# Scan inputs made by TensorE in the last steps of a selective-scan kernel

## The chip, the cores and the metric

One Trainium2 chip. The kernel runs on all 8 cores; each core takes 2 of the 16 images and shares nothing with the others. The metric is the device time in microseconds (us) of the slowest core. Engines in the text: TensorE (PE, and PEld for its weight loads), VectorE (DVE), ScalarE (ACT), GpSimd (POOL), and SyncE (SP), which only issues DMAs. Everything is float32 except the one-row bias matmuls.

## The reference, cut to what matters

```python
# x: (16, 128, 64, 64); D_INNER 256, D_STATE 16, DT_RANK 16, K = 2 directions
h  = silu(dwconv3x3(conv1x1(x, fc1)))
xi, z = split(conv1x1(h, in_proj)); xi = silu(xi)          # 256 channels each
# for each direction k (tokens forward, tokens backward), L = 4096 tokens:
dt, B, C = split(x_proj[k] @ xi)                           # 16 + 16 + 16 rows
dt = softplus(dt_proj[k] @ dt + dt_b)
def step(hs, inp):                                         # for every token
    dA = exp(dt_t[..., None] * A[None])
    hs = hs * dA + (dt_t * x_t)[..., None] * B_t[:, :, None, :]
    y_t = einsum('bkcn,bkn->bkc', hs, C_t)
y = ys[:, 0] + ys[:, 1, :, ::-1]  (+ D * xs)
out = fc2(ln(out_proj(ln(y) * silu(z)))) + x
```

For every token, channel c and state n there is one recurrence `h = h * exp(dt[c] * A[c, n]) + dt[c] * x[c] * B[n]`. Below, "the decay" is the exponential, u is the term `dt * x * B[n]`, and `hc = h * C[n]` is what is summed over the 16 states into y.

## The kernel before, in words

The tokens of one image and direction go in 8 windows of 512 (WIN). One window in one direction is a *step*: 2 images x 2 directions x 8 windows = 32 steps, s = 0 to 31. Channels lie on 128 partitions in two halves, a = 1 and a = 0, half 1 first. Within a step the 16 states n = 0 to 15 are the slots of a hand-written order: every engine has its own program `step(st)` that loops over n, and semaphores tie them.

For one state the engines do this:

- VectorE, *plain state*: `make_u` (line 1276) multiplies `dtx_bank` (dt*x, in PSUM) by the row B[n] into `u_bank`, once for each half; then `scan` (line 1283), once for each half, writes h from the decay in SBUF and u in PSUM.
- VectorE, *exchanged state* (`is_swapped`, four a step): no `make_u`. GpSimd makes u for both halves in SBUF in the place of the decay (line 1382), ScalarE writes the two decays into `u_bank` (`swapped_decays`, line 1023) once the scan before has freed each half, and the scan takes its two operands the other way round.
- ScalarE makes the decays of the plain states two states ahead (line 1003) and saves the last column of h every second state (`keep_carry`, line 1017).
- GpSimd: hc for both halves (line 1395) after h.
- TensorE: `add_y`, 8 transposes of hc into `y_bank` (line 578), LAG = 3 states behind.

h, hc and the decays stand in rings of RING = 4 states: scan n waits for hc of n-4, hc of n waits for the sum of n-4. `u_bank` is two PSUM banks, one for each half, for all states.

Around this each step prepares the next one: `low_ranks` (TensorE), `copy_low` (ScalarE), B and C rows through DRAM and back on all partitions, `dt_proj`, `dt_linear` and `dt_softplus`, `dt_sum` and `dt_times_x` (GpSimd, lines 1367 and 1377), `fill_dtx`. Steps up to s = 20 also compute convolution and input projection of a later piece of the image (`UNITS[s]`). Steps 21 to 31 have no such piece ("alone"); step 21 still ends the last one's projection. Where the direction is backward (k = 1: steps 8 to 15 and 24 to 31) a finished window is post-processed in two stages over two steps: the first norm (`post1`: statistics on VectorE, root on GpSimd, `normalize` on ScalarE, `turn1` on TensorE) and, a step later, `post2` (`out_proj`, second norm, `turn2`, then `add_x` and `fc2`, lines 693 and 698, in TensorE's slot 12). Of the alone steps 25 to 31 have post1, 26 to 31 have post2.

## Time and profile before

| | us |
|---|---|
| median of 3 runs (1873.23 to 1878.48) | 1876.08 |
| the profiled execution | 1880.91 |
| its span on the slowest core (core 4) | 1879.1 |
| spans of the other cores | 1864.1 to 1873.6 |

| engine | busy, share of the span |
|---|---|
| VectorE | 92% |
| GpSimd | 90% |
| TensorE (matmul) | 80% |
| ScalarE | 69% |

The profile is read as one execution of the program on core 4. A window of it is named by its start and end in us from the first instruction. Step s is taken from the first scan of step s to the first scan of step s+1: step 21 begins at 1234.5, 22 at 1287.2, 24 at 1391.5, 25 at 1443.9, 28 at 1609.7, 31 at 1779.0, and the last scan ends at 1833.5.

### The profile page before, as it was taken

The numbers are of one execution on the slowest core, as the hardware profiler recorded it, in microseconds if no ns is written. First come the engines' busy times: TensorE is split into PE (matmuls) and PEld (weight loads), VectorE is DVE, ScalarE is ACT, GpSimd is POOL, SyncE is SP. The second block draws the span as 40 slices with busy tenths as digits, with TensorE's granted clock in tenths as the row PEclk, the third lists the DMA queues.
The fourth block names the chain that finished last, engine by engine and source line by source line (L and its number), as shares of the span: only waits on it lengthen the run. The fifth ranks groups of instructions, "written<-read, shape, count | busy, mean of one in ns | idle before, by whom it ended". The sixth has DMA issues, their size and how long they took to land.

```text
span 1879.1 us, 22740 instructions; the slowest of 8 cores (1864.1 to 1879.1 us)
## 1 busy us (share of the span) xinstructions
PE 1494.7 (80%) x7012; PEld 1128.9 (60%) x7012; DVE 1732.5 (92%) x2088; ACT 1297.0 (69%) x2191; POOL 1693.6 (90%) x854
## 2 busy tenths in 40 slices
PE   5999998888888998898877887776665777776675
PEld 4777776666666766676655665554444555454553
DVE  1769999999989999999999999999999999999991
ACT  1777878777667787877787767665555676666653
POOL 0378889999989999999999999999999999999992
PEclk9788779987677777778989877865666577877776
DMA  3656554666555555556556555554545455545431
GB/s 79 189 164 178 168 172 165 211 190 198 186 185 182 176 200 174 188 176 201 187 191 207 192 182 186 193 193 159 169 174 182 170 177 173 188 174 182 171 135 33
DMA packets 111646, 328.90 MB, mean 175 GB/s; under 512 B 44982, under 2 KB 62608, under 8 KB 78756
## 3 DMA queue, kind: packets, MB, share of 16 engines
q10 hardware_dynamic: 38912, 270.55, 41.9%
q1 hardware_dynamic: 72612, 56.90, 10.8%
q8 instruction: 55, 0.90, 0.2%
q14 instruction: 67, 0.55, 0.1%
HBM read 304.35 MB, written 23.07 MB: 174 GB/s over the span
## 4 chain that ended last, share of the span: by engine, by line
POOL 31%; issue 18%; PE 4%; ACT 2%; DMA 0%; DVE 0%; POOLq 0%; SPq 0%; ACTq 0%; DVEq 0%
POOL hc L1395 19%; POOL decay L1382 7%; POOL dt L1367 2%; PE y_bank L578 2%; POOL dtx L1377 1%; POOL rstd L1349 1%; POOL gated L1360 1%; DMA dt_b<-in_dt_b 0%; PE pre_bank L588 0%; PE pre_bank L612 0%; ACT o L1071 0%; ACT yt L1071 0%; DVE h L1283 0%; ACT decay L1003 0%; PE u_bank L675 0%
## 5 line engine op out<-in xcount | busy, mean ns | idle before, releaser
L1395 POOL TENSOR_TENSOR hc<-h,bc_rows 128x1024 f32<-128x1024 f32 x512 | 1201.6, 2360 | 139.8 <-DVE h L1283 116.6
L578 PE MATMUL y_bank<-ident,hc 128*128 128x128 f32 x4096 | 685.2, 325 | 230.5 <-POOL hc L1395 209.7
L1283 DVE TENSOR_TENSOR_SCAN h<-decay,carry,u_bank 128x512 f32<-128x512 f32 x684 | 836.1, 1266 | 12.1 <-ACT carry L1017 12.1
L578 PEld LDWEIGHTS y_bank<-ident,hc 128*128 128x128 f32 x4096 | 580.6, 168 | 409.1 <-POOL hc L1395 306.7
L1003 ACT ACTIVATE decay<-dt,A 128x512 f32<-128x512 f32 x788 | 521.3, 713 | 76.8 <-DVE h L1283 55.5
L1276 DVE TENSOR_TENSOR u_bank<-dtx_bank,bc_rows 128x512 f32<-128x512 f32 x788 | 502.0, 684 | 7.8 <-ACT dtx_bank L977 7.8
L1382 POOL TENSOR_TENSOR decay<-dtx,bc_rows 128x1024 f32<-128x1024 f32 x118 | 278.9, 2363 | 5.5 <-DMA bc_rows<-bc_scratch 5.5
L1283 DVE TENSOR_TENSOR_SCAN h<-u_bank,carry,decay 128x512 f32<-128x512 f32 x212 | 258.7, 1263 | 16.8 <-issue 14.7
L1023 ACT ACTIVATE u_bank<-dt,A 128x512 f32<-128x512 f32 x236 | 161.4, 689 | 142.3 <-DVE h L1283 141.2
L588 PE MATMUL post_bank<-x_halo,conv_w 128*128 128x256 f32 x504 | 139.3, 429 | 12.8 <-ACT xi L917 10.2
L588 PE MATMUL pre_bank<-x_halo,conv_w 128*128 128x256 f32 x504 | 140.8, 427 | 0.0
L1283 DVE TENSOR_TENSOR_SCAN h<-decay,u_bank 128x512 f32<-128x512 f32 x104 | 120.7, 1202 | 6.6 <-ACT carry L1017 6.0
L588 PEld LDWEIGHTS post_bank<-x_halo,conv_w 128*128 128x128 f32 x504 | 104.8, 218 | 29.4 <-issue 14.4
L612 PE MATMUL pre_bank<-xi,low_w 128*48 128x512 f32 x128 | 90.5, 848 | 39.4 <-ACT xi_out L917 15.1
L588 PEld LDWEIGHTS pre_bank<-x_halo,conv_w 128*128 128x128 f32 x504 | 104.1, 218 | 14.8
L985 ACT ACTIVATE dt_exp<-pre_bank,dt_b 128x512 f32<-128x512 f32 x63 | 43.3, 687 | 73.9 <-PE pre_bank L622 73.6
L622 PE MATMUL pre_bank<-low_rows,dt_w 16*128 16x512 f32 x126 | 89.9, 800 | 1.7 <-ACT dt_lin L986 1.4
L1377 POOL TENSOR_TENSOR dtx<-dt,xi 128x512 f32<-128x512 f32 x62 | 79.3, 1278 | 0.0
L1367 POOL TENSOR_TENSOR dt<-dt_exp,dt_lin 128x512 f32<-128x512 f32 x62 | 79.2, 1277 | 0.0
L675 PE MATMUL post_bank<-out_w,gated 128*128 128x256 f32 x232 | 73.8, 453 | 2.8 <-ACT o L1049 2.8
L977 ACT COPY dtx_bank<-dtx 128x512 f32<-128x512 f32 x64 | 36.4, 588 | 47.2 <-DVE u_bank L1276 28.5
L612 PEld LDWEIGHTS pre_bank<-xi,low_w 128*48 128x48 f32 x128 | 17.4, 160 | 81.0 <-issue 45.6
(153 smaller groups left out, 1522.3 us busy)
## 6 DMA issues: line engine op xcount, KB each, us to landing
bc_rows<-bc_scratch ACTq DMA_DIRECT2D x256, 1024.0 KB, 5.3
xi<-xi_scratch SPq DMA_DIRECT2D x24, 512.0 KB, 6.1
...
```

The costliest lines, as they stand in the source:

```text
L578: return mm(out, in_, ident[:, :], is_transpose=True, start=start, stop=True, skip_group_check=True)
L588: last = mm(out, conv_w[:, tap, a * P:(a + 1) * P], x_halo[par][:, dy:dy + ROWS, dx:dx + W], start=(tap == 0), stop=False)
L612: last = mm(pre_bank[0:LOW, :], low_w[:, c, :], xi[par][:, c, :], start=(c == 0), stop=(c == HALVES - 1))
L622: mm(pre_bank[:, :], dt_w[:, a * P:(a + 1) * P], low_rows[0:RANK, :], start=True, stop=True).then_inc(s_dtp, 1)
L1003: last = run(decay[:, n % RING, a, :], dt[s % 2][:, a, :], ACT.Exp, scale=A[:, s // WINS % DIRS, a, n:n + 1])
L1023: run(u_bank[a][:, :], dt[s % 2][:, a, :], ACT.Exp, scale=A[:, s // WINS % DIRS, a, n:n + 1]).then_inc(s_sdecay, 1)
L1276: V.tensor_tensor(u_bank[a][:, :], dtx_bank[a][:, :], bc_rows[:, n % C_RING, 0, :], ALU.mult).then_inc(done, 1)
L1283: V.tensor_tensor_scan(h[:, n % RING, a, way], rows[0], rows[1], 0.0 if st.fresh else carry[:, n, a:a + 1], ALU.mult, ALU.add).then_inc(do ...
L1367: G.tensor_tensor(dt[par][:, a, :], dt_exp[:, a, :], dt_lin[:, a, :], ALU.add).then_inc(s_dt, 1)
L1377: G.tensor_tensor(dtx[:, a, :], dt[par][:, a, :], xi[par][:, a, :], ALU.mult).then_inc(s_dtx, 1)
L1382: G.tensor_tensor(decay[:, n % RING, :, :], dtx[:, :, :], bc_rows[:, n % C_RING, 0, :].rearrange("p (a n) -> p a n", a=1).broadcast_to((P, ...
L1395: G.tensor_tensor(hc[:, n % RING, :, :], h[:, n % RING, :, :], bc_rows[:, n % C_RING, 1, :].rearrange("p (a n) -> p a n", a=1).broadcast_t ...
```

## The change

Steps 21 to 31 get a third kind of state, the *diagonal state*. u[c, t] = sum over t' of dtx[c, t'] * (B[t'] if t' = t else 0): a matmul of dt*x, transposed, with a matrix that has B[n] on its diagonal. The parts:

- TensorE transposes dtx once a step (`turn_dtx`, slot 1, 8 transposes) and ScalarE copies the result to SBUF (`copy_turned`, two copies of 128x512).
- A diagonal is 4 blocks of 128x128, B row times identity. GpSimd makes four a step (`make_diagonal`, 128x512, states 5, 9, 11, 13 in slots 2, 6, 8, 10). From step 22 on ScalarE makes one, for state 7 in slot 5, from a transposed copy of B (`turn_b` on TensorE, `keep_b`, `scalar_diagonal`: four activations of 128x128).
- TensorE makes u of such a state (`diagonal_u`): for each half 4 matmuls of 128x128 into `u_bank`, each half once its scan of the state before is done. The decay is made in SBUF by ScalarE as for a plain state.
- In steps 21 to 31 only state 3 stays exchanged (before: 4, 6, 8, 11, or 10 when the direction is backward). In steps 7 and 16 to 20 the exchanged state 11 becomes 12.
- In all steps ScalarE's order changes: `copy_low` goes from slot 1 to slot 2, behind the slot's other work; `silu_xi_z` of the late piece, `finish_out` and `affine1` move within their slots; `moments_out` goes one slot earlier; in step 0 two groups of SiLUs go one or two slots earlier.

```diff
-EXCHANGED = ((4, 0), (6, 3), (8, 5), (11, 8))
+EXCHANGED = ((4, 0), (6, 3), (8, 5), (12, 8))
 EXCHANGED_POST = ((4, 0), (6, 3), (8, 5), (10, 7))
+EXCHANGED_ALONE = ((3, 15),)
+EXCHANGED_POST_ALONE = ((3, 15),)
...
+DIAGONAL_ALONE = ((5, 2), (9, 6), (11, 8), (13, 10))
+DIAGONAL_POST_ALONE = ((5, 2), (9, 6), (11, 8), (13, 10))
+BY_SCALAR_ALONE = ((7, 5), )
+BY_SCALAR_POST_ALONE = ((7, 5), )
...
+            def turn_dtx(s):
+                pe.wait_ge(s_dtx, HALVES * (s + 1))
...
+                for a, bank in enumerate((pre_bank, post_bank)):
+                    for j in range(BLOCKS):
+                        last = turn(bank[:, j * P:(j + 1) * P], dtx[:, a, j * P:(j + 1) * P], start=True)
+                    last.then_inc(s_turn, 1)
...
+            def diagonal_u(s, n, a):
+                count = s * STATES + n
...
+                pe.wait_ge((s_h, s_h1)[a], count)
+                for j in range(BLOCKS):
+                    last = mm(u_bank[a][:, j * P:(j + 1) * P], dtx_t[:, j, a * P:(a + 1) * P],
+                              diagonal_at(diagonals_before(count))[:, j, :], start=True, stop=True)
+                last.then_inc((s_pu0, s_pu1)[a], 1)
...
                 for n in range(STATES):
-                    after_sums = st.early is None and n in (3, 4)
+                    if is_diagonal(s, n):
+                        for a in (1, 0):
+                            diagonal_u(s, n, a)
+                    after_sums = st.early is None and n in (3, 4, 5)
...
+            def copy_turned(s):
+                for a, bank in enumerate((pre_bank, post_bank)):
+                    act.wait_ge(s_turn, HALVES * turned_before(s) + a + 1)
...
+            def scalar_diagonal(s, n):
...
+                for j in range(BLOCKS):
+                    last = run(diagonal_at(k)[:, j, :], ident[:, :], ACT.Copy, scale=b_t[:, s % 2, j, n:n + 1])
+                last.then_inc(s_adiag, 1)
...
-                    if n == (6 if st.first else 1) and not st.last:
-                        copy_low(s + 1, nxt)
...
+                    if st.post2 and n == FINISH_SLOT:
+                        finish_out(st.p2)
...
+                    if n == (6 if st.first else 2 if diagonals(s) else 2) and not st.last:
+                        copy_low(s + 1, nxt)
...
-                    if not is_swapped(s, n):
+                    if not is_swapped(s, n) and not is_diagonal(s, n):
                         wait(dve, s_h1, count)
                         make_u(n, 1, s_u1)
...
+                    elif is_diagonal(s, n):
+                        dve.wait_ge(s_pu1, diagonals_before(count + 1))
...
+            def make_diagonal(s, n):
...
+                G.tensor_tensor(diagonal_at(diagonals_before(count)),
+                                bc_rows[:, n % C_RING, 0, :].rearrange("p (j n) -> p j n", j=BLOCKS),
+                                ident.rearrange("p (j n) -> p j n", j=1).broadcast_to((P, BLOCKS, P)),
+                                ALU.mult).then_inc(s_diag, 1)
```

VectorE, states 7 to 13 of step 30, before. `h<-...` is the pair of scans (the order names them SCALAR_TENSOR_TENSOR), `u_bank<-dtx_bank,bc_rows` the pair of `make_u`, and a scan that reads `u_bank,carry,decay` is of an exchanged state:

```order
L1283 SCALAR_TENSOR_TENSOR h<-decay,carry,u_bank 128x512 x2
L1283 SCALAR_TENSOR_TENSOR h<-u_bank,carry,decay 128x512 x2
L1276 TENSOR_TENSOR u_bank<-dtx_bank,bc_rows 128x512 x2
L1283 SCALAR_TENSOR_TENSOR h<-decay,carry,u_bank 128x512 x2
L1283 SCALAR_TENSOR_TENSOR h<-u_bank,carry,decay 128x512 x2
L1276 TENSOR_TENSOR u_bank<-dtx_bank,bc_rows 128x512 x2
L1283 SCALAR_TENSOR_TENSOR h<-decay,carry,u_bank 128x512 x2
L1276 TENSOR_TENSOR u_bank<-dtx_bank,bc_rows 128x512 x2
L1283 SCALAR_TENSOR_TENSOR h<-decay,carry,u_bank 128x512 x2
L1276 TENSOR_TENSOR u_bank<-dtx_bank,bc_rows 128x512 x2
L1283 SCALAR_TENSOR_TENSOR h<-decay,carry,u_bank 128x512 x2
```

The same states in the changed kernel; x4 is the pair of a plain state and the pair of the diagonal state behind it:

```order
L1478 SCALAR_TENSOR_TENSOR h<-decay,carry,u_bank 128x512 x2
L1471 TENSOR_TENSOR u_bank<-dtx_bank,bc_rows 128x512 x2
L1478 SCALAR_TENSOR_TENSOR h<-decay,carry,u_bank 128x512 x4
L1471 TENSOR_TENSOR u_bank<-dtx_bank,bc_rows 128x512 x2
L1478 SCALAR_TENSOR_TENSOR h<-decay,carry,u_bank 128x512 x4
L1471 TENSOR_TENSOR u_bank<-dtx_bank,bc_rows 128x512 x2
L1478 SCALAR_TENSOR_TENSOR h<-decay,carry,u_bank 128x512 x4
```

Of four pairs of `make_u` in this stretch three are left, in front of states 8, 10 and 12; the odd states have none.

TensorE, slots 10 to 13 of step 30, before (`o` is turned for the second norm, `x_in` and `o_t` are `add_x` and `fc2`):

```order
L578 MATMUL post_bank<-ident,o 128x128 x4
L578 MATMUL y_bank<-ident,hc 128x128 x8
L578 MATMUL post_bank<-ident,o 128x128 x4
L578 MATMUL y_bank<-ident,hc 128x128 x8
L693 MATMUL post_bank<-x_in,ident 128x512
L698 MATMUL post_bank<-o_t,fc_w 128x512 x2
L578 MATMUL y_bank<-ident,hc 128x128 x8
L578 MATMUL post_bank<-ident,yt 128x128 x4
```

The same slots in the changed kernel; `u_bank<-z_out,dtx_t` and `u_bank<-xi_out,dtx_t` are the diagonal states 11 and 13:

```order
L691 MATMUL post_bank<-ident,o 128x128 x4
L893 MATMUL u_bank<-z_out,dtx_t 128x128 x8
L691 MATMUL y_bank<-ident,hc 128x128 x8
L691 MATMUL post_bank<-ident,o 128x128 x4
L691 MATMUL y_bank<-ident,hc 128x128 x8
L806 MATMUL post_bank<-x_in,ident 128x512
L811 MATMUL post_bank<-o_t,fc_w 128x512 x2
L893 MATMUL u_bank<-xi_out,dtx_t 128x128 x8
L691 MATMUL y_bank<-ident,hc 128x128 x8
L691 MATMUL post_bank<-ident,yt 128x128 x4
```

The u of a diagonal state stands in TensorE's in-order queue ahead of its slot's sums and behind all of the slot before: that of state 13 behind `add_x` and `fc2`.

## Rows read from the trace of the kernel before

**Rows 1.** The page: busy us, share of the span, instructions of each engine.

```profile
PE 1494.7 (80%) x7012; PEld 1128.9 (60%) x7012; DVE 1732.5 (92%) x2088; ACT 1297.0 (69%) x2191; POOL 1693.6 (90%) x854
```

**Rows 2.** Windows by step: length; busy PE, PEld, DVE, ACT, POOL; PEclk; DMA share, GB/s.

```profile
1234.50:1287.20 52.70, 34.58 (x137) 24.96 (x138) 52.11 (x57) 32.66 (x58) 51.79 (x25) 0.60 0.54 185
1287.20:1339.40 52.20, 33.87 (x136) 24.02 (x135) 51.98 (x58) 28.97 (x51) 50.83 (x25) 0.60 0.50 171
...
1391.50:1443.90 52.40, 32.59 (x154) 22.70 (x152) 50.08 (x57) 30.03 (x52) 51.49 (x25) 0.70 0.51 185
1443.90:1497.60 53.70, 37.61 (x160) 27.48 (x159) 53.64 (x65) 33.27 (x61) 51.91 (x27) 0.63 0.48 165
1497.60:1553.40 55.80, 39.52 (x193) 28.87 (x192) 55.37 (x74) 37.83 (x71) 55.51 (x31) 0.78 0.54 182
1609.70:1666.20 56.50, 40.04 (x197) 29.46 (x196) 55.50 (x74) 38.64 (x72) 56.21 (x31) 0.77 0.51 180
...
1779.00:1833.60 54.60, 38.38 (x198) 31.28 (x197) 54.17 (x71) 27.94 (x49) 54.08 (x28) 0.75 0.37 135
```

**Rows 3.** Timeline, step 22, states 5 to 7: start us, us, engine, line, operation.

```profile
1303.70 2.45 DVE L1283 TENSOR_TENSOR_SCAN h<-decay,carry,u_bank 128x512 f32<-128x512 f32 x2
...
1305.02 0.69 ACT L1023 ACTIVATE u_bank<-dt,A 128x512 f32<-128x512 f32 x1 [1.54 <-DVE h L1283]
1306.06 2.44 DVE L1283 TENSOR_TENSOR_SCAN h<-u_bank,carry,decay 128x512 f32<-128x512 f32 x2
...
1309.59 2.45 DVE L1283 TENSOR_TENSOR_SCAN h<-decay,carry,u_bank 128x512 f32<-128x512 f32 x2
```

**Rows 4.** GpSimd's groups in step 28: count, busy us, mean ns, idle before.

```profile
L1395 POOL TENSOR_TENSOR hc<-h,bc_rows 128x1024 f32<-128x1024 f32 x17 | 39.8, 2356 | 0.0
L1382 POOL TENSOR_TENSOR decay<-dtx,bc_rows 128x1024 f32<-128x1024 f32 x4 | 9.4, 2348 | 0.0
L1367 POOL TENSOR_TENSOR dt<-dt_exp,dt_lin 128x512 f32<-128x512 f32 x2 | 2.6, 1288 | 0.0
```

**Rows 5.** TensorE bursts (timeline) and the loads of a line (source view).

```profile
1307.38 1.97 PE L578 MATMUL y_bank<-ident,hc 128*128 128x128 f32 x8 [2.65 <-POOL hc L1395]
...
1622.06 1.09 PE L578 MATMUL y_bank<-ident,hc 128*128 128x128 f32 x8 [1.92 <-POOL hc L1395]
...
1628.58 1.03 PE L675 MATMUL post_bank<-out_w,gated 128*128 128x256 f32 x4
...
L729 PEld LDWEIGHTS post_bank<-norm_b,fc_w x4: 223/224/224, 39.8 to 40.2; 128*128 128x128 f32 x4
```

**Rows 6.** Timeline of TensorE in step 28, slots 12 and 13.

```profile
1651.12 1.16 PE L578 MATMUL y_bank<-ident,hc 128*128 128x128 f32 x8
...
1652.12 1.02 PE L693 MATMUL post_bank<-x_in,ident 128*128 128x512 f32 x2
...
1652.98 1.88 PE L698 MATMUL post_bank<-o_t,fc_w 128*128 128x512 f32 x4
```

**Rows 7.** Windows of steps 16 and 20, and short late ones; columns as in Rows 2.

```profile
965.90:1021.40 55.50, 43.24 (x228) 31.24 (x229) 53.49 (x74) 44.52 (x79) 55.21 (x31) 0.94 0.65 201
1182.40:1234.50 52.10, 39.47 (x190) 29.72 (x190) 51.99 (x57) 35.86 (x60) 51.20 (x25) 0.80 0.53 183
...
1347.60:1395.40 47.80, 30.79 (x110) 21.52 (x110) 47.68 (x53) 25.11 (x38) 46.82 (x23) 0.50 0.51 173
1316.80:1320.30 3.50, 3.15 (x15) 2.75 (x16) 3.50 (x5) 1.34 (x2) 3.50 (x2) 0.51 0.84 286
1320.30:1323.70 3.40, 0.49 (x4) 0.26 (x4) 3.40 (x4) 2.56 (x5) 3.40 (x3) 1.00 0.10 41
```

**Rows 8.** ScalarE's groups in step 28, columns as in Rows 4.

```profile
L1071 ACT ACTIVATE o<-o,shift,rstd 128x256 f32<-128x256 f32 x4 | 2.1, 590 | 0.9 <-POOL shift L1352 0.9
...
L1017 ACT COPY carry<-h 128x4 f32<-128x4 f32 x8 | 1.4, 181 | 0.0
...
L977 ACT COPY dtx_bank<-dtx 128x512 f32<-128x512 f32 x2 | 1.1, 581 | 0.0
```

**Rows 9.** Waits in step 28: us in total, times, longest us.

```profile
DVE h L1283 <- ACT carry L1017: 0.6, 1, 0.6
...
DVE h L1283 <- POOL decay L1382: 0.3, 1, 0.3
```

More of the change, by code:

```diff
@@ L750, in project @@
             def project(st, n):
-                if st.last:
-                    return
                 s1, par = st.s + 1, 1 - st.parity
-                if n == (3 if st.first else 1):
+                turned = len(diagonals(st.s)) > 0
+                if n == 8 and not st.last and diagonals_by_scalar(s1):
+                    turn_b(s1)
+                if n == 1 and turned:
                     if st.finish is not None:
                         pe.wait_ge(s_xia, st.finish + 1)
-                    low_ranks(s1, par)
@@ L760, in project @@
-                first_dt = 5 if st.first else 3
-                if n in (first_dt, first_dt + 1):
-                    dt_proj(s1, n - first_dt)
+                        pe.wait_ge(s_za, st.finish + 1)
+                    turn_dtx(st.s)
+                if n == (3 if st.first else 2 if turned else 1):
+                    wait(pe, s_bturned, b_turned_before(st.s + 1))
+                    if turned:
+                        pe.wait_ge(s_turned, HALVES * turned_before(st.s + 1))
+                    if st.finish is not None:
+                        pe.wait_ge(s_xia, st.finish + 1)
+                    if not st.last:
+                        low_ranks(s1, par)
@@ L764, in step @@
+                dt_slots = (5, 6) if st.first else (3, 4) if not turned else (3, 5) if st.late is None else (3, 4)
+                if n in dt_slots and not st.last:
+                    dt_proj(s1, dt_slots.index(n))
             def step(st):
@@ L1135, in step @@
                             nc.scalar.preload_act_table_set(LN_EXP_SET)
+                    if n == 8 + 1 and not st.last and diagonals_by_scalar(s + 1):
+                        keep_b(s + 1)
+                    for state, slot in diagonals_by_scalar(s):
+                        if n == slot:
+                            scalar_diagonal(s, state)
                     if made_ahead(s, n + 3):
@@ L1158, in step @@
                         total_y(s, st.p1)
-                    if n == (9 if st.first else 5) and not st.last:
+                    if n == (9 if st.first else 6 if diagonals(s) else 5) and not st.last:
                         dt_softplus(s + 1)
+                    if n == 0 and st.finish is not None:
+                        nc.scalar.preload_act_table_set(SILU_SET)
+                        silu_xi_z(st.finish)
+                        nc.scalar.preload_act_table_set(LN_EXP_SET)
                     if n == 15 and not st.last:
```

132 lines of the change are left out of this document (114 added, 18 removed).

## The prediction

> **What bounds the kernel now.** I read the page's line of engines first [rows 1]: VectorE is busy 92% and GpSimd 90% of the span, TensorE and ScalarE less. That is an average over unlike stages, so I cut the trace by steps [rows 2]. In the first steps without convolution (21 to 23) VectorE is busy 52.1 of 52.7 us and 51.98 of 52.2 us: it is the bound, with GpSimd 1 us behind it (50.8). Step 24 starts its recurrences afresh and has shorter scans: VectorE 50.1, GpSimd 51.5 of 52.4 us. With post-processing (step 28; 27, 29 and 30 are the same to 0.1 us) GpSimd is busy 56.2 of 56.5 us, VectorE 55.5: GpSimd is the bound, and VectorE's missing 1 us are two waits [rows 9], one for a carry of ScalarE and one for a u of GpSimd. Both engines must therefore lose work for a step to get shorter, and the step then lasts as long as the busier of them, with its new waits. TensorE has room in time (34 of 52 us, 40 of 56), but note its clock: 0.60 in step 22 means that only a fifth of the step ran at 2.4 GHz, the rest at 1.2 GHz.
>
> **What VectorE loses.** Its cost of a state is the distance between starts [rows 3]: from an exchanged state's scans to the next plain one's 3.53 us, from a plain one's to an exchanged one's 2.36. The pair of `make_u` is thus worth 1.17 us. An alone step had 12 plain states and has 10 (1 exchanged, 5 diagonal): 2.34 us less. Step 21 has 11: 1.17 less.
>
> **What GpSimd loses.** Three u of 2.35 us each go (7.05), four diagonals of 128x512 come; the nearest row is `dt_sum`, same shape, 1.29 us (5.15) [rows 4]. Net 1.9 us less. The identity is read with a repeat, which no row shows; between 1.2 and 2.4 us each (the price of a full u) the step would lose 2.2 us or gain 2.5. I take 1.29, since the count of elements has set every row there.
>
> **What it costs.** *ScalarE*: two copies of 0.58 us, `keep_b`, and four activations of 128x128. A copy of 4 columns takes 0.18 us, one activation of 256 columns 0.59 [rows 8]; I take 0.35 each, 1.4 together, range 0.7 to 2.4. About 2.9 us come on 29 to 39 busy us of a step, and its eight tightly timed decays in `u_bank` become two. The diagonal of state 7 is issued in slot 5, two states before it is read. Behind it in ScalarE's queue stand the decays of state 8, three scans ahead of their use. I cost all this at nought; if the cover failed it would be 1 to 2 us a step.
>
> *TensorE's handover.* This is the term that decides. An exchanged state had its decay written by ScalarE in 0.69 us while VectorE did the other half's scan, 1.18 us, so nobody waited [rows 3]. Now 4 float32 matmuls must fit there. Each float32 matmul is two passes in the trace (the four instructions of two `out_proj` matmuls in [rows 5]), so a half is 8 loads and 8 matmuls of 128 columns. Two rows bound it from below and above: the 8 transposes of a sum, 1.09 us at 2.4 GHz and 1.97 us at 1.2 GHz; and `out_proj`, 4 instructions of twice the columns in 1.03 us, so 8 in 2.0. The load of 128x128 float32 weights takes 0.22 us and four start within 0.4 us (39.8 to 40.2), one each 0.13 us, as in the transposes. I take the sums' row. With 0.05 us at each end (ScalarE started 0.05 us after the scan's end in [rows 3]):
> - at 2.4 GHz: 0.05 + 1.09 + 0.05 = 1.19 against 1.18, and VectorE overlaps its own starts by 0.1: a wait of 0.1 us. The other half is ready in time.
> - at 1.2 GHz: 2.07 against 1.18, 0.9 us, and the other half is late again, as TensorE comes to it 0.8 us late and takes 1.9 us for VectorE's 1.2: 0.7 us. Together 1.6 us, more than the 1.17 us that a `make_u` pair costs.
>
> State 7 of a post2 step is an exception: the statistics of `o` (1.7 us) stand before its scans and cover the handover.
>
> *TensorE's queue.* Ahead of the u of state 13 in a post2 step stand the sum of state 8, `turn2`, the sum of 9, `add_x` and `fc2`. From the start of the sum to the end of `fc2` [rows 6] shows 3.7 us (1651.12 to 1654.86), the queue free at 3.5; the sum of 8 and `turn2` add 1.5, and in front of these is the second half of state 11's u, 1.1. From the end of scan 10 that makes 0.05 + 1.1 + 1.5 + 3.5 + 1.2 = 7.35 us. VectorE in that time has two scans' pairs and one `make_u` pair, 2.36 + 3.53 = 5.9. So about 1.5 us of new wait in each of steps 26 to 31. The sums of later states are queued behind it, but GpSimd needs them four states on.
>
> **The sum with the clock at 2.4 GHz.** Step 21: 1.17 less, 4 x 0.1 more: 0.8 us gained. 22 and 23: 2.34 - 0.5 = 1.8 each. 24: VectorE 48.3, GpSimd 49.6, so 2.5. 25: 1.8. 26: VectorE 55.4 - 2.3 + 0.3 + 1.5 = 54.9, GpSimd 53.6: 0.9. 27 to 30: VectorE 55.5 - 2.3 + 1.8 = 55.0, GpSimd 54.3, so 55.1 for 56.5: 1.35 each, 5.4. 31: 0.9. Together 16 us. Every diagonal state at 1.2 GHz takes 1.6 us back; there are 4 + 10 x 5 = 54.
>
> **How many are at 1.2 GHz.** The stretch 1347.6 to 1395.4 had sums almost alone and stayed at 0.50 throughout [rows 7]. Step 20, with convolution matmuls in slots 7 to 11, was granted 0.80; step 16, with post-processing too, 0.94. The change adds some 11 us of TensorE work a step, most of it not transposing and in slots 5 to 13; that brings step 22 (33.9) above step 20 (39.5), and step 28 (40.0) above step 16 (43.2). At 1.2 GHz this load would nearly fill the engine, and a full stretch (3.15 of 3.5 us busy) was followed by one at 1.00. So in steps 26 to 31 I expect nearly none, and in steps 21 to 25 about one in each: state 5, after a slot 4 with one sum alone. 5.5 in all, 9 us. 16 - 9 = 7 us gained.
>
> The Trainium skill, "TensorE: Matmul & The Clock Gate", Part 4 (PE-mode transpose), says that transposes do not count as activity the way matmuls do. The stretch at 0.50 agrees; the full stretch before 1320.3 held nothing but sums and was still followed by the high level, so the rule holds here in part. By it the added matmuls, which don't transpose, would hold the clock up wherever they stand: the first rival below.
>
> **The first 21 steps.** `copy_low` in slot 2 is waited for by `dt_proj` behind a sum; exchanged 12 for 11 moves a `make_u` by one state; SiLUs earlier in step 0 meet a TensorE that is still computing their input. I cost these at nought, from 2 us gained to 3 lost. The last 45 us behind the last scan stay.
>
> The sum is made on the profiled execution, 1880.9 us (span 1879.1), which gives 1874; it lies 4.8 us over the median, so on the median 1876.1 it gives **1869**.
>
> **Rivals.**
> - *The clock stays up and the queue is ahead of VectorE.* No diagonal at 1.2 GHz, and the wait for `fc2` shrinks until GpSimd bounds the post steps at 54.3. For it: the load above. Against: slot 4 and slots 14 and 15 hold sums alone. 16 + 4 = 20 us: 1856.
> - *The clock stays down, slower.* A third of the diagonals, 18, at 1.2 GHz: 16 - 29 = -13: 1889. All 54 would give 1946. It decides from 10 diagonals on (nothing left), and from 14 the loss is over 0.3%. For it: the low share of steps 21 to 25 before (0.60 to 0.70). Against: the full stretch followed by 1.00.
> - *The waits eat what was saved.* The handover is priced by columns (8 in 1.5 us or more rather than 1.1), or ScalarE comes late with a diagonal: another 0.3 us at each of the 54 waits is 16 us. Where GpSimd bounds, half of that is hidden: about 1876.
> - *GpSimd's diagonal costs a full u.* Then the post steps gain nothing and steps 21 to 24 about half: 1879; I put it with the one before.
>
> **Chances.** Forecast 0.40, clock up 0.24, waits eat it 0.18, clock down 0.18. The range reaches to both outer rivals and leaves out their far ends: 1854 to 1890. About 0.3% (5.6 us) is what a measurement can tell from no change. Faster by more: clock up, and six tenths of the forecast's own spread of 1861 to 1876, 0.50; same 0.28; slower 0.22.
>
> **What the changed profile would show.** Steps 22 and 23 at about 52 us and 27 to 30 at 55.1; VectorE's waits on `u_bank` of TensorE short (0.1) at most states, 1 to 1.6 us at state 5 of steps 21 to 25 and about 1.5 us at state 13 of the post2 steps; GpSimd's 128x512 product with the identity at 1.3 us; a granted clock over 0.8 in steps 26 to 31. The prediction is wrong if halves of a diagonal's u last more than 1.2 us at the high clock, if PEclk stays near 0.6, or if steps 0 to 20 move by more than 3 us.

## The result and the profile after

| | before | after |
|---|---|---|
| median of 21 runs each, us | 1878.9 | 1888.7 |
| ratio, 95% interval | | 1.0041 (1.0023 to 1.0059) |
| the profiled execution's span, slowest core (core 4 in both), us | 1879.1 | 1886.9 |

The change makes the kernel slower by 0.4%, some 8 us; forecast was 0.4% faster. The ratio leaves out six of the 21 runs of after, in which one half of the chip ran slower (the median of the other 15 is 1885.1), and in three experiments below (*kept_busy*, *state4_exchanged*, *filled*) cores 4 to 7 of the profiled execution were disturbed in the same way, so their stretches are read from cores 0 to 3. Everywhere else a stretch is the median of the 8 cores. "The wait ahead of a state" is always worked out the same way: for each half, the start of its scan less the end of VectorE's instruction before it, plus the 0.09 us by which these two overlap where nothing is waited for; both halves are added.

| stretch | before, us | after, us | forecast change | measured |
|---|---|---|---|---|
| step 0 | 64.6 | 60.8 | 0 | -3.8 |
| steps 1 to 6 | 324.5 | 319.3 | 0 | -5.2 |
| steps 7 to 20 | 775.1 | 772.6 | 0 | -2.5 |
| steps 22 and 23 | 104.3 | 109.7 | -0.4 | +5.4 |
| steps 27 to 30 | 225.6 | 228.8 | -5.4 | +3.2 |
| steps 21 to 31 together | 598.4 | 615.0 | -7 | +16.6 |

So two things happened that the sum has not: steps 21 to 31 became 17 us longer, and the first seven steps, costed at nought, 9 us shorter. (The 2.5 us of steps 7 to 20 are within the spread of the cores, 767 to 783 us before.)

The page of after, engines (against [rows 1]: TensorE has 992 matmuls more, VectorE 22 us of work less, GpSimd 20 us less):

```profile
PE 1469.0 (78%) x8004; PEld 1160.2 (61%) x8004; DVE 1710.3 (91%) x2046; ACT 1318.7 (70%) x2263; POOL 1673.1 (89%) x865
```

Windows by step of after, core 4, steps 22, 24, 25, 28, 29 and 31; columns as in [rows 2]:

```profile
1271.50:1327.30 55.80, 37.90 (x229) 31.51 (x228) 50.14 (x54) 30.91 (x58) 49.81 (x26) 0.84 0.46 159
...
1385.30:1438.60 53.30, 36.13 (x229) 28.92 (x228) 48.16 (x54) 31.07 (x57) 47.15 (x25) 0.85 0.48 165
1438.60:1494.50 55.90, 42.66 (x257) 35.20 (x257) 51.71 (x61) 35.65 (x67) 51.26 (x28) 0.84 0.46 165
...
1612.30:1670.90 58.60, 48.66 (x292) 39.45 (x291) 53.28 (x69) 40.16 (x78) 55.14 (x32) 0.88 0.52 173
1670.90:1728.30 57.40, 45.76 (x284) 36.17 (x283) 53.24 (x70) 40.34 (x78) 53.32 (x32) 0.92 0.54 177
...
1786.90:1841.80 54.90, 42.95 (x284) 38.28 (x282) 52.20 (x67) 30.00 (x54) 50.99 (x29) 0.89 0.37 135
```

Step 22 shows it all. VectorE's work fell from 51.98 to 50.14 us and GpSimd's from 50.83 to 49.81, as forecast, and the granted clock rose from 0.60 to 0.84. Yet the step took 55.8 us: VectorE, hardly ever idle before, now stands still for 5.7 of them. GpSimd's product with the identity costs what `dt_sum` did ([rows 4], 1288 ns); step 28 of after:

```profile
L1586 POOL TENSOR_TENSOR xi_out<-bc_rows,ident 128x512 f32<-128x512 f32 x3 | 3.9, 1290 | 0.0
```

What VectorE waits for, in step 22 and in step 28 of after (against [rows 9]):

```profile
DVE h L1478 <- PE u_bank L893: 5.4, 4, 3.5
...
DVE h L1478 <- PE u_bank L893: 5.1, 4, 3.0
```

Most of it stands ahead of one state, 5. Summed over steps 21 to 31 (mean of the cores, us):

| wait ahead of state | 5 | 7 | 9 | 11 | 13 | all 16 |
|---|---|---|---|---|---|---|
| after | 27.7 | 3.0 | 7.6 | 2.9 | 9.4 | 51.5 |
| before | 0.0 | 0.1 | 0.0 | 0.1 | 0.0 | 9.6 |

VectorE in step 22 of after, timeline, states 4 to 7 (the same place as [rows 3]; all of one slot's scans are in one row):

```profile
1284.46 2.45 DVE L1478 TENSOR_TENSOR_SCAN h<-decay,carry,u_bank 128x512 f32<-128x512 f32 x2
1290.39 2.45 DVE L1478 TENSOR_TENSOR_SCAN h<-decay,carry,u_bank 128x512 f32<-128x512 f32 x2 [3.49 <-PE u_bank L893]
...
1296.90 2.45 DVE L1478 TENSOR_TENSOR_SCAN h<-decay,carry,u_bank 128x512 f32<-128x512 f32 x2 [0.52 <-PE u_bank L893]
```

And TensorE in the same stretch, from the sum of the step before's last state to the u of state 5 (columns as in [rows 5]):

```profile
1275.24 1.09 PE L691 MATMUL y_bank<-ident,hc 128*128 128x128 f32 x8
1282.83 1.94 PE L691 MATMUL y_bank<-ident,hc 128*128 128x128 f32 x8 [6.50 <-ACT y L1347]
1284.70 2.07 PE L735 MATMUL pre_bank<-low_rows,dt_w 16*128 16x512 f32 x2
1286.70 1.97 PE L691 MATMUL y_bank<-ident,hc 128*128 128x128 f32 x8
1288.46 2.79 PE L893 MATMUL u_bank<-xi_out,dtx_t 128*128 128x128 f32 x16
```

ScalarE, which it waited for:

```profile
1279.88 0.69 ACT L1211 ACTIVATE u_bank<-dt,A 128x512 f32<-128x512 f32 x1 [1.03 <-DVE h L1478]
1281.05 0.69 ACT L1211 ACTIVATE u_bank<-dt,A 128x512 f32<-128x512 f32 x1 [0.48 <-DVE h L1478]
1281.68 1.00 ACT L1347 COPY y<-y_bank 128x1024 f32<-128x1024 f32 x1
1282.58 0.57 ACT L1116 COPY low_rows<-pre_bank 48x512 f32<-48x512 f32 x1
```

Read upwards: state 5's first half bank was free at about 1285.7, when state 4's first scan ended. TensorE came to it at 1288.5, since a sum, `dt_proj` and a sum stood ahead, all at 1.2 GHz. They began at 1282.8 because the sum of state 0 waited for ScalarE's copy of y, and that copy stood behind the decays of exchanged state 3, which wait for VectorE's scans. Before, the exchanged state was 4, whose decays are written one slot later. TensorE was idle for 6.5 us and its clock then down.

### The profile page after: what moved, and what is told of

Its sections match the earlier page's. It is cut to its first block, busy times and chain, and to the rows that moved or that the text cites. A ratio compares the mean times of both kernels' runs of the same rounds, so it can differ in the third digit from the quotient of the medians.

```text
span 1886.9 us, 24980 instructions; the slowest of 8 cores (1866.6 to 1886.9 us)
## 1 busy us (share of the span) xinstructions
PE 1469.0 (78%) x8004; PEld 1160.2 (61%) x8004; DVE 1710.3 (91%) x2046; ACT 1318.7 (70%) x2263; POOL 1673.1 (89%) x865
## 4 chain that ended last, share of the span: by engine, by line
POOL 30%; issue 24%; DVE 18%; PE 17%; ACT 7%; DMA 1%; ACTq 1%; DVEq 0%; POOLq 0%; SPq 0%
POOL hc L1608 20%; DVE h L1478 13%; PE y_bank L691 5%; POOL decay L1595 5%; DVE u_bank L1471 5%; PE u_bank L893 4%; PE pre_bank L735 2%; ACT decay L1191 2%; POOL dtx L1578 2%; POOL dt L1567 1%; POOL rstd L1549 1%; PE post_bank L701 1%; PE u_bank L701 1%; PE post_bank L788 1%; ACT u_bank L1211 1%
## 5 line engine op out<-in xcount | busy, mean ns | idle before, releaser
L1478 DVE TENSOR_TENSOR_SCAN h<-decay,carry,u_bank 128x512 f32<-128x512 f32 x744 | 909.2, 1262 | 64.3 <-PE u_bank L893 48.8
L691 PE MATMUL y_bank<-ident,hc 128*128 128x128 f32 x4096 | 600.1, 297 | 194.9 <-POOL hc L1608 137.8
L691 PEld LDWEIGHTS y_bank<-ident,hc 128*128 128x128 f32 x4096 | 514.5, 154 | 324.0 <-POOL hc L1608 224.9
L1191 ACT ACTIVATE decay<-dt,A 128x512 f32<-128x512 f32 x854 | 564.6, 713 | 134.4 <-DVE h L1478 114.6
L1595 POOL TENSOR_TENSOR decay<-dtx,bc_rows 128x1024 f32<-128x1024 f32 x85 | 201.1, 2366 | 4.8 <-DMA bc_rows<-bc_scratch 4.8
L1211 ACT ACTIVATE u_bank<-dt,A 128x512 f32<-128x512 f32 x170 | 117.1, 691 | 122.9 <-DVE h L1478 122.7
L1478 DVE TENSOR_TENSOR_SCAN h<-u_bank,carry,decay 128x512 f32<-128x512 f32 x152 | 184.9, 1257 | 4.0 <-POOL decay L1595 2.0
L893 PE MATMUL u_bank<-z_out,dtx_t 128*128 128x128 f32 x432 | 66.9, 316 | 31.7 <-DVE h L1478 30.2
L893 PEld LDWEIGHTS u_bank<-z_out,dtx_t 128*128 128x128 f32 x432 | 62.6, 226 | 38.4 <-issue 36.3
L893 PE MATMUL u_bank<-xi_out,dtx_t 128*128 128x128 f32 x432 | 63.9, 306 | 23.5 <-DVE h L1478 19.9
```

The source lines that it names most:

```text
L691: return mm(out, in_, ident[:, :], is_transpose=True, start=start, stop=True, skip_group_check=True)
L893: last = mm(u_bank[a][:, j * P:(j + 1) * P], dtx_t[:, j, a * P:(a + 1) * P], diagonal_at(diagonals_before(count))[:, j, :], start=True, st ...
L1191: last = run(decay[:, n % RING, a, :], dt[s % 2][:, a, :], ACT.Exp, scale=A[:, s // WINS % DIRS, a, n:n + 1])
L1211: run(u_bank[a][:, :], dt[s % 2][:, a, :], ACT.Exp, scale=A[:, s // WINS % DIRS, a, n:n + 1]).then_inc(s_sdecay, 1)
L1478: V.tensor_tensor_scan(h[:, n % RING, a, way], rows[0], rows[1], 0.0 if st.fresh else carry[:, n, a:a + 1], ALU.mult, ALU.add).then_inc(do ...
L1595: G.tensor_tensor(decay[:, n % RING, :, :], dtx[:, :, :], bc_rows[:, n % C_RING, 0, :].rearrange("p (a n) -> p a n", a=1).broadcast_to((P, ...
```

## The experiments

The first three kernels weigh two readings of the wait at state 5: Q, the queue behind the copy of y, and C, the clock after idle time.

**y_first.** The copy of y in slot 2 goes ahead of the exchanged state's decays:

```diff
+                    if n == 2 and diagonals(s) and st.post1:
+                        total_y(s, st.p1)
                     if is_swapped(s, n + 1):
                         swapped_decays(s, n + 1)
...
-                    if n == 2 and st.post1:
+                    if n == 2 and not diagonals(s) and st.post1:
                         total_y(s, st.p1)
```

(The same for the copy to `y0`.)

> The changed kernel with one move: in steps 21 to 31 ScalarE copies the y sums of the window (total_y or the copy to y0) at the head of slot 2, ahead of the decays of the exchanged state 3, instead of behind them. Theory Q (queue): the wait at state 5 (2 to 4 us a step, 28 us over steps 21 to 31) comes from that copy, which stands behind two decays that wait for scan 2, so TensorE's sum of state 0 starts only 11.3 us into the step and all behind it is late. Then the sum starts at about 7 us, the wait at state 5 falls under 0.7 us, steps 21 to 31 go from 615 to about 595 us, the total to 1864 to 1870. Theory C (handover at the low clock, as predicted): TensorE still reaches state 5 at 1.2 GHz after its idle time, the wait stays at 1 to 1.6 us, and the total is 1878 to 1884.

Ratio 1.0019 (0.9997 to 1.0041). The wait ahead of state 5 fell from 27.7 to 12.6 us, and 5.7 us of new wait came ahead of state 3, whose decays are now late. Steps 21 to 31: 608.0 us. TensorE in step 22, core 0:

```profile
1280.84 1.43 PE L691 MATMUL y_bank<-ident,hc 128*128 128x128 f32 x8 [2.08 <-POOL hc L1614]
1284.93 2.07 PE L735 MATMUL pre_bank<-low_rows,dt_w 16*128 16x512 f32 x2 [2.67 <-ACT low_rows L1116]
1286.93 1.97 PE L691 MATMUL y_bank<-ident,hc 128*128 128x128 f32 x8
1288.69 3.38 PE L893 MATMUL u_bank<-xi_out,dtx_t 128*128 128x128 f32 x16
```

The sum is early now, but `dt_proj` waits for `copy_low` in the same place of ScalarE's queue. The engine idles twice and makes the u in 3.38 us instead of 2.2. The wait at state 5 fell by half and not to the 0.7 us a step that Q forecast, and the time of these steps by 7 us and not by 20: Q holds in part.

**kept_busy and kept_busy_8.** Nothing moves; TensorE gets matmuls that nobody reads ahead of the sum that waits, four in the one and eight in the other, in steps 21 to 24:

```diff
+                    if n == LAG and diagonals(s) and not st.post1 and not st.post2:
+                        for _ in range(4):
+                            mm(post_bank[:, :], ident[:, :], xi[par][:, 0, :], start=True, stop=True)
                     if n >= LAG:
                         add_y(s, n - LAG, st.left, st)
```

> The changed kernel with four extra float32 matmuls of 128x512 (results unused, in post_bank) in slot 3 ahead of the sum of state 0, in steps 21 to 24 alone: TensorE works through most of the 6.5 us in which it waits for ScalarE's copy, but the copy comes no earlier. If the clock is part of the wait at state 5, these steps keep 2.4 GHz in slots 3 to 5 and the wait falls from 2.1 to 4.1 us to under 1 us in them (total 6 to 10 us less than the changed kernel). If only the late start counts, the wait stays at 3 to 4 us or grows by what the extra matmuls last (total the same or up to 8 us more).

With four: ratio 1.0068 (1.0033 to 1.0104), which overlaps with that of after, and state 5 of steps 22 and 23 waits 4.0 us (cores 0 to 3; after, the same cores: 3.2). The two steps took 116.1 us instead of 109.6, since states 7, 9 and 13 came late too. That looked like a verdict against C, but the four end 3.4 us or more before the sum begins in step 22, and in steps 22 and 23 that sum ran at 1.2 GHz again (1.94 us) on all four cores but one of step 23. In step 21 they end less than 0.8 us ahead of it, the clock was up, and the wait fell from 2.27 to 0.24. So in steps 22 and 23 the test was not one of the clock. The one with eight is:

> The changed kernel with eight matmuls of 128x512 whose results nobody reads on TensorE in slot 3 of steps 21 to 24, ahead of the sum that waits for ScalarE's copy of y (kept_busy had four; they ended 3.4 us before the sum, and the granted clock had fallen again when it began). Eight last 7.2 us at 2.4 GHz and fill the whole idle stretch, so the queue is as late as in the changed kernel and only the clock differs. Theory QC (both add up: TensorE is late by the queue, and then at 1.2 GHz because it had been idle): with the sum, dt_proj, the next sum and the half of u at 2.4 GHz (1.04, 1.12, 1.04 and 1.1 us) the wait ahead of state 5 in steps 22 to 24 falls from 3.4 to 4.1 us to 1.0 to 1.3, the value of steps 29 and 30 where the clock was up, and steps 22 and 23 together from 109.7 to about 105 us. Theory Q alone (the queue sets it): the wait stays over 3 us whatever the clock is.

TensorE in step 22 of kept_busy_8, core 0 (the step begins at 1267.6):

```profile
1270.54 7.03 PE L937 MATMUL post_bank<-xi,ident 128*128 128x512 f32 x16
1278.91 1.06 PE L691 MATMUL y_bank<-ident,hc 128*128 128x128 f32 x8 [1.34 <-ACT y L1350]
1279.91 1.12 PE L735 MATMUL pre_bank<-low_rows,dt_w 16*128 16x512 f32 x2
1280.96 1.09 PE L691 MATMUL y_bank<-ident,hc 128*128 128x128 f32 x8
1281.96 2.24 PE L893 MATMUL u_bank<-xi_out,dtx_t 128*128 128x128 f32 x16
```

The sum begins 11.3 us into the step, exactly as late as in after (1282.83 - 1271.5), and everything behind it runs at 2.4 GHz. State 5's wait in steps 22 and 23 is 0.43 us instead of 3.39, less than the 1.0 expected; steps 22 and 23 take 106.2 us instead of 109.7. In step 21 the wait rose from 2.09 to 3.26: there the eight begin 7 us or more into the step and end at 14.0 to 16.3, so the filling itself stood in the way of the sum. Ratio 0.9996 (0.9966 to 1.0026). The same late queue costs 3.4 us where it runs at 1.2 GHz and 0.4 at 2.4. The trace of after makes the same comparison by itself: in step 21 the sum begins 11.33 us into the step on every core; on cores 2, 6 and 7 it and all behind it run at 2.4 GHz and state 5 waits 0.24 us, on cores 0 and 4 they run at 1.2 GHz and it waits 4.1. Even so the two steps stay 2 us over those of before (104.3): the waits ahead of states 7, 9, 11 and 13 are left.

**order_only.** No diagonals; steps 21 to 31 have the exchanged states of before. What is left is ScalarE's new order (and exchanged state 12 for 11).

```diff
-EXCHANGED_ALONE = ((3, 15),)
+EXCHANGED_ALONE = ((4, 0), (6, 3), (8, 5), (11, 8))
...
-DIAGONAL_ALONE = ((5, 2), (9, 6), (11, 8), (13, 10))
+DIAGONAL_ALONE = ()
...
-BY_SCALAR_ALONE = ((7, 5), )
+BY_SCALAR_ALONE = ()
```

> The changed kernel without any diagonal state and with the exchanged states of before in steps 21 to 31: what is left is ScalarE's new order in all steps and the exchanged state 12 for 11 in steps 7 and 16 to 20. From the two traces steps 0 to 6 took 9 us less with it and steps 7 to 20 about 1 us less, so I expect 1868 to 1870, a ratio of 0.995. The rival: the gain in the first steps is an accident of these executions; then 1877 to 1880.

Ratio **0.9925** (0.9903 to 0.9947), steps 21 to 31 back at 598.2 us. The part costed at nought is worth 14 us on the median, and the diagonals alone, with the exchanged states that go with them, cost 1.0041 / 0.9925 = 1.012, some 22 us; by the stretches of steps 21 to 31 it is 17.

**first_step and low_in_slot1** split that gain. The first is the kernel before with the SiLUs of step 0 moved alone, the second is order_only with `copy_low` back in slot 1:

```diff
-                        if n == 5:
+                        if n == 3:
                             nc.scalar.preload_act_table_set(SILU_SET)
                             silu_xi(2, pre_bank)
```

> The kernel before with the edits of step 0 alone: SiLUs of pieces 2 and 3 in slot 3 instead of 5, SiLU of the early piece in slot 10 instead of 11. Step 0 went from 64.6 to 60.8 us in the changed kernel. If these two edits did it, this is 3 to 4 us faster than before (0.998) and the wait at state 2 of steps 1 to 6 (0.4 to 2.5 us) stays; if copy_low's move did it, this is the same as before.

```diff
-                    if n == (6 if st.first else 2 if diagonals(s) else 2) and not st.last:
+                    if n == (6 if st.first else 1) and not st.last:
                         copy_low(s + 1, nxt)
```

> The kernel of order_only (no diagonals, only ScalarE's new order), with one part of that order undone: copy_low back in slot 1, ahead of the decays of the exchanged state. Theory L: the 5 us that steps 1 to 6 lost in order_only (324.5 us before, 320.0 then, median of the cores) come from this move, because with it the decays of exchanged state 2 no longer stand behind a copy that waits for TensorE. Then steps 1 to 6 go back to 324 us, VectorE's wait ahead of state 2 in step 1 to about 2.5 us (1.0 in order_only), and the ratio goes from 0.9925 to about 0.995. Theory M: the gain comes from the other moves (the finished piece's SiLUs behind the decays in slot 0, the norms' scaling a slot earlier). Then steps 1 to 6 stay at 320 us and the ratio stays at 0.9925. By both, step 0 stays at 60.8 us (64.6 before).

first_step: step 0 at 60.8 us, ratio 0.9975 (0.9962 to 0.9989). low_in_slot1: steps 1 to 6 back at 323.8 us (320.0 in order_only), ratio 0.9941 (0.9925 to 0.9958). The wait ahead of state 2, the first exchanged one of these steps, over steps 1 to 6 (mean of the cores): 5.7 us before, 5.3 here, 1.1 in order_only and after. In slot 1 `copy_low` stands ahead of the decays of state 2 and waits for TensorE. Theory L holds for the steps; the ratio moved less than it said, and the two intervals overlap. Steps 0 and 1 to 6 make up 8 to 9 of the 14 us, and the rest is not settled. (The stretch behind the last scan is 45.6 us before and 43.9 in order_only, but 45.7 in after with the same order, so that is not it.)

**no_state5.** The changed kernel with state 5 plain:

```diff
-DIAGONAL_ALONE = ((5, 2), (9, 6), (11, 8), (13, 10))
+DIAGONAL_ALONE = ((9, 6), (11, 8), (13, 10))
```

> The changed kernel without the diagonal state 5: state 5 is plain again in steps 21 to 31, the other four diagonals stay. It gives VectorE one pair of make_u a step back (11 x 1.17 = 13 us) and takes 27.7 us of waits ahead of state 5 away. Theory P (the place): the wait belongs to state 5's place in TensorE's queue, behind a sum that waits for ScalarE's copy of y and behind dt_proj, and does not move on. Then the waits ahead of states 7, 9, 11 and 13 stay at 3, 8, 3 and 9 us, steps 21 to 31 take 615 - 28 + 13 = 600 us, and the ratio is 1.0041 - 15/1880 = 0.996. Theory F (the first diagonal pays): whichever diagonal state comes first finds TensorE late and at 1.2 GHz. Then the wait ahead of state 7 grows by 1.5 us or more in each step, steps 21 to 31 take 610 us or more and the ratio is 1.001 or more.

Ratio 0.9977 (0.9960 to 0.9994), steps 21 to 31 607.1 us, between the two. Part of the wait moved on: state 7's rose from 0.72 to 2.4 us in steps 22 and 23. Still the sum of all waits fell from 51.5 to 29.9 us, more than the 13 us of work that VectorE got back: this diagonal costs more than it saves. Of the two theories P has the sum of the waits nearly right, and F the length of the steps.

**state4_exchanged.** State 4 exchanged instead of 3, all diagonals kept:

```diff
-EXCHANGED_ALONE = ((3, 15),)
+EXCHANGED_ALONE = ((4, 0),)
```

> The changed kernel with state 4 exchanged instead of state 3 in steps 21 to 31, all five diagonals kept. ScalarE then writes the exchanged state's decays in slot 3, so that its copy of y and copy_low in slot 2 stand behind nothing that waits for a scan. Theory Q (the queue): the waits ahead of state 5 fall from 27.7 us in steps 21 to 31 to under 10 with no new one at states 3 and 4 (under 2 us together); steps 21 to 31 take about 595 us, under those of the kernel before (598.4), and the ratio is about 0.994. Theory C (the clock): state 5 still meets TensorE at 1.2 GHz after a slot with little work and pays at least 1.5 us in most steps, over 15 us in all; steps 21 to 31 take 603 us or more and the ratio is 0.998 or more.

Ratio 1.0010 (0.9992 to 1.0027); steps 21 to 31 on cores 0 to 3 611.8 us (after, the same cores: 614.0). TensorE in step 22, core 0:

```profile
1276.84 1.06 PE L691 MATMUL y_bank<-ident,hc 128*128 128x128 f32 x8 [1.19 <-ACT y L1347]
1277.83 1.12 PE L735 MATMUL pre_bank<-low_rows,dt_w 16*128 16x512 f32 x2
1280.86 1.97 PE L691 MATMUL y_bank<-ident,hc 128*128 128x128 f32 x8 [1.91 <-POOL hc L1608]
1285.68 3.75 PE L893 MATMUL u_bank<-xi_out,dtx_t 128*128 128x128 f32 x16 [2.85 <-DVE h L1478]
```

The queue is clear: TensorE waits for the scan (DVE h) and starts 0.14 us behind it. But it has been idle for 1.9 and 2.85 us, the granted clock fell to 1.2 GHz at 1280.4, and the u takes 3.75 us: state 5 waits 1.6 us there, the forecast's price of a diagonal at 1.2 GHz. Theory C holds here. An empty queue is no cure by itself: the clock alone costs 1.6 us a step, the late queue alone 0.4 (kept_busy_8), and the two together 3.4.

**from_26, o_first, diagonal_early, late_four.** Diagonals only in steps 26 to 31, with state 4 exchanged; steps 21 to 25 as before, ScalarE's new order everywhere.

```diff
-    if s == 0 or UNITS[s][1] is not None or UNITS[s - 1][1] is not None:
+    if s < 26:
         return ()
...
-        return DIAGONAL_POST_ALONE if s // WINS % DIRS else DIAGONAL_ALONE
+        return DIAGONAL_POST_ALONE if s >= 26 else ()
```

> Diagonal states only in steps 26 to 31, where the granted clock was 0.76 to 0.86 with them, with state 4 exchanged there; steps 21 to 25 are those of the kernel before, and ScalarE's new order is kept everywhere. Theory H (at 2.4 GHz and with the queue clear they pay): the waits ahead of a diagonal are 0.24 us, 0.94 at state 13; VectorE needs 56.4 - 1.2 - 2.3 + 1.9 = 54.8 us in each of steps 27 to 30 and GpSimd under 55, so these four take about 220 us (225.6 before) and all of 26 to 31 about 8 us less than before; the ratio is 0.9925 - 8/1880 = 0.988. Rival (GpSimd or what stands beside the scans bounds these steps, or the first of them pays for the level of the clock): steps 27 to 30 stay over 224 us and the ratio is 0.9925 or more.

Ratio 0.9923 (0.9902 to 0.9943); steps 27 to 30 225.2 us: no gain over before (225.6) or order_only (225.4), where 220 were expected. State 5 waits 1.16 us. (The expectation puts the granted clock of these steps in after too low; core 4 shows 0.84 to 0.92.) o_first puts `copy_o` of slot 3 ahead of the exchanged state's decays:

```diff
+                    if n == 3 and st.post2 and diagonals(s):
+                        copy_o(st.p2, 0)
                     if is_swapped(s, n + 1):
                         swapped_decays(s, n + 1)
```

> The kernel of from_26 (diagonals in steps 26 to 31 only, state 4 exchanged there) with one more change of order in those steps: in slot 3 ScalarE's copy of o stands ahead of the exchanged state's decays instead of behind them. In from_26 TensorE stood idle for 2.5 us waiting for that copy, and the u of state 5 behind it then took 3.3 us for its 16 matmuls, at 1.2 GHz, against 2.2. Theory C (idle in front of the first diagonal lowers the clock and makes it late): without most of that idle time the wait ahead of state 5 falls from 1.2 us to under 0.6, steps 27 to 30 from 225.2 to about 222 us, and the ratio to 0.990. Rival: TensorE then stands idle a little later instead, waiting for VectorE's scan, the wait stays at 1 us and the ratio at 0.9925.

Ratio 0.9927 (0.9898 to 0.9957), steps 27 to 30 224.4 us. States 9, 11 and 13 settle at 0.24, 0.24 and 0.94, but state 5 still waits 1.19: theory C missed. In step 30 (core 0, from 1698.8) the trace names a third cause:

```profile
1715.64 2.88 PE L893 MATMUL u_bank<-xi_out,dtx_t 128*128 128x128 f32 x16 [2.32 <-POOL xi_out L1588]
```

TensorE waits for GpSimd's *diagonal*. It is written from 1714.26 to 1715.54, while state 4's scan had freed the bank at 1714.7: GpSimd runs some microseconds behind VectorE at the start of these steps. So the last kernel moves that product alone, one slot ahead:

```diff
-DIAGONAL_POST_ALONE = ((5, 2), (9, 6), (11, 8), (13, 10))
+DIAGONAL_POST_ALONE = ((5, 1), (9, 6), (11, 8), (13, 10))
```

> The kernel of o_first with GpSimd's diagonal for state 5 one slot earlier (slot 1 instead of 2) in steps 26 to 31. In steps 27 to 30 of o_first, GpSimd ended that diagonal 16.7 to 16.8 us into the step, 0.8 us after the scan that frees the half bank (15.9), and TensorE, idle since 14.5, began the u right behind it. Theory G (in the steps with post-processing it is GpSimd's late diagonal that makes state 5 wait): with the diagonal ready by 14.5 the wait ahead of state 5 falls from 1.19 to under 0.4 us, steps 27 to 30 from 224.4 to about 221 us, and the ratio from 0.9927 to 0.991. Rival (the u then starts with the scan but at 1.2 GHz, or the exchanged state's u, which GpSimd makes in slot 0, or hc of state 1 become late in its place): the sum of waits ahead of states 3 to 5 stays over 1 us and the steps at 224 us or more.

Ratio **0.9902** (0.9868 to 0.9935). Windows of steps 27 to 29, core 0, and the u of state 5 in step 28:

```profile
1533.90:1588.50 54.60, 44.88 (x288) 35.81 (x287) 53.26 (x69) 39.85 (x79) 54.11 (x32) 0.94 0.53 186
1588.50:1643.20 54.70, 44.96 (x288) 35.91 (x287) 53.36 (x69) 39.95 (x79) 54.19 (x32) 0.94 0.50 186
1643.20:1697.90 54.70, 44.96 (x288) 35.92 (x287) 53.36 (x70) 39.96 (x79) 54.20 (x32) 0.94 0.55 186
```

```profile
1604.62 2.24 PE L893 MATMUL u_bank<-xi_out,dtx_t 128*128 128x128 f32 x16 [0.35 <-DVE h L1480]
```

State 5 waits 0.27 us, all 32 of these steps but one (eight cores) take 54.7 us, and the four together 218.7 instead of 225.6 before. GpSimd is busy 54.2 of 54.7: it is the bound. Theory G holds, and by more than expected (221). This kernel beats before and after. Its ratio is the lowest of all tried, but the interval overlaps with that of order_only; what speaks for the diagonals in it is the stretch of steps 26 to 31, 328.8 us against 336.2 in order_only.

Last, o_first without state 5's diagonal (late_four):

> The kernel of o_first without the diagonal state 5: in steps 26 to 31 states 7, 9, 11 and 13 are diagonal, state 4 is exchanged and state 5 is plain. VectorE has one pair of make_u more in each of these steps (1.17 us), and the wait ahead of state 5 (1.19 us in steps 27 to 30 of o_first) goes. Theory P (at 2.4 GHz a diagonal away from slot 5 pays, and state 5's does not pay): steps 27 to 30 lose the 56.9 us form that half of them had and take 222 to 223 us (224.4 in o_first, 225.6 before), the waits ahead of 7, 9, 11 and 13 stay at 0, 0.24, 0.24 and 0.94 us; the ratio is 0.991 to 0.992. Rival (state 5's u is what keeps TensorE at 2.4 GHz for the next ones): a diagonal behind it is then late by 1 us or more, the steps stay at 225 us or over, and the ratio is over 0.9935.

Ratio 0.9926 (0.9903 to 0.9948), steps 27 to 30 223.6 us. The wait ahead of 5 is gone, that ahead of state 9 rose from 0.24 to 0.67: a diagonal less, and a little of the wait inherited by a later one. The steps came out longer than the 222 to 223 us expected and well under the rival's 225.

**filled.** The order of o_first with diagonals in steps 21 to 24 too, and unread matmuls in TensorE's idle stretches there:

```diff
+                    if diagonals(s) and not st.post1 and not st.post2:
+                        for _ in range({3: 2, 4: 3, 6: 1}.get(n, 0)):
+                            for c in range(HALVES):
+                                mm(post_bank[:, c * INNER:(c + 1) * INNER], ident[:, :], out_w[:, c, :], start=True, stop=True)
```

> The order of o_first, with the diagonal states also in steps 21 to 24 (state 4 exchanged there too) and, in these four steps only, matmuls whose results nobody reads in the stretches where TensorE has nothing to do: 4, 6 and 2 of 128x256 at the end of slots 3, 4 and 6, some 1.8, 2.7 and 0.9 us at 2.4 GHz. Step 25 is that of the kernel before. Nothing is moved in a queue against state4_exchanged except this filling. Theory C (what is left of the waits there is the clock, which falls because the queue is now empty for 2 to 5 us ahead of state 5): the wait ahead of state 5 in steps 22 to 24 falls from 1.7 us to 0.3, and that ahead of state 7 from 1.6 to about 0.8 (ScalarE's diagonal comes late whatever the clock); steps 22 and 23 take 104.3 us or less (109.8 in state4_exchanged, 104.3 before), step 24 51.5 or less. Rival (the filling itself is in the way of the work, or the clock falls elsewhere): steps 22 and 23 stay over 107 us. By C the ratio is 0.990 or less, by the rival 0.994 or more.

Ratio 0.9953 (0.9926 to 0.9980). On cores 0 to 3 state 5 of steps 22 and 23 waits 0.50 us (state4_exchanged: 1.62) and state 7 0.70 (1.49), so the clock was the cause of these waits; but the two steps take 105.8 us, over the 104.3 of before, since state 9, 11 or 13 is now and then late by 1.5 us. Half of C's expectation is missed: the waits fell, but the diagonals of these steps did not pay, and steps 21 to 31 take 602.7 us on the median of the cores read, against 596.1 in o_first, which has no diagonals there.

## Why the prediction was wrong

**Right.** VectorE's loss of 2.3 us a step and GpSimd's of 1.9 (50.14 for 51.98; diagonals at 1290 ns). The rise of the clock (0.79 to 0.92 in steps 22 to 31). The price of a diagonal at 1.2 GHz, 1.6 us: 1.5 to 1.6 at state 5 of state4_exchanged and at states 9, 11 and 13. That state 13 waits behind `fc2` was right too; its size was forecast at 1.5 us and measured 0.94.

**The step that failed** is "at 2.4 GHz ... a wait of 0.1 us", taken for every diagonal state, with "about one in each: state 5" at 1.2 GHz in steps 21 to 25 only: 9 us in all, with 1 us for the rest of state 5, for what measured 27.7 at state 5 alone. That is 17 to 18 of the 24 us between the forecast of steps 21 to 31 (-7) and the measurement (+16.6). It priced the handover as if TensorE, the diagonal and the clock stood ready. The prediction walked through TensorE's queue ahead of state 13 and not ahead of state 5. There three things are late:

- In all these steps the queue: the sum of state 0 begins 11.3 us into each (11.0 in step 24), since ScalarE's copy of y is behind the decays of exchanged state 3; `dt_proj` and another sum come behind it. The change "only state 3 stays exchanged" was costed for VectorE and not for what is queued behind it on ScalarE.
- The clock *because of* that wait. The forecast took the clock from the load of a whole step. The load did rise, but in step 22 the sums and the u come right behind an idle stretch of 6.5 us. With the stretch filled and the queue as late, the wait is 0.43 us.
- In steps 26 to 31 GpSimd's diagonal, written in slot 2 by an engine some microseconds behind VectorE. It gives waits of 1.0 to 1.6 us at 2.4 GHz. In 20 of the 32 steps 27 to 30 (eight cores) the wait was 3.05 to 3.1, and there it was the clock again: the queue is equally late in all of them. Core 0 of after, first step 28 (wait 3.06, the u begins 18.98 us into the step), then step 29 (wait 1.31, at 17.16 right behind the diagonal); both sums begin 11.33 us into their step:

```profile
1612.28 1.78 PE L691 MATMUL y_bank<-ident,hc 128*128 128x128 f32 x8 [4.02 <-ACT yt L1219]
1613.98 2.07 PE L735 MATMUL pre_bank<-low_rows,dt_w 16*128 16x512 f32 x2
...
1669.65 1.06 PE L691 MATMUL y_bank<-ident,hc 128*128 128x128 f32 x8 [1.38 <-ACT yt L1219]
1670.65 1.12 PE L735 MATMUL pre_bank<-low_rows,dt_w 16*128 16x512 f32 x2
```

*A term mis-sized.* The handover at 2.4 GHz cost 0.24 us and not 0.1. State 7 of the six post2 steps waits for nothing, as forecast; for the other 48 diagonals 0.14 us more is 6.7 us. States 9, 11 and 13 at 1.2 GHz brought another 8 or so, where the forecast had none. ScalarE's diagonal of state 7, "issued two states before it is read", came late in steps 22 to 25: TensorE's `u_bank` waits 1.5 us for it and VectorE 0.6 to 0.9 a step on the mean, 3.0 us in all.

*The other step that failed* is "The first 21 steps ... I cost these at nought": they gave 9 us in steps 0 to 6, three times what the prediction named as a sign of being wrong. That `copy_low` left the place ahead of the decays of state 2 was read as a risk for `dt_proj`, though the wait of up to 2.5 us at state 2 stood in the trace of before.

**The rivals.** "The waits eat what was saved" is nearest in kind, 0.3 us more at each of 54 waits; in fact the excess sits at one state, 28 of 51 us. "The clock stays down" was wrong in its condition (the granted clock of steps 22 to 31 rose from about 0.7 to 0.88) and near in its time, 1889, by chance. Of the rule cited from the Trainium skill, "TensorE: Matmul & The Clock Gate", Part 4 (PE-mode transpose), the consequence drawn was that the added matmuls hold the clock up wherever they stand. The trace agrees for the mean of a step, and kept_busy_8 for matmuls that end 1.3 us or less ahead of the sum. It does not hold wherever they stand: in kept_busy after 3.4 us, and in state4_exchanged after 1.9 and 2.85 us without work, the next burst ran at 1.2 GHz. The length of the idle time alone does not decide it: in after the sum of state 0 ran at 1.2 GHz behind 2.85 us (step 31, core 0) and at 2.4 behind 2.92 (step 29, core 5).
